# A decoder layer on one core: float16 pairs and transposing transfers in place of float32r pairs and TensorE transposes

**Profile.** The page is one execution under the profiler, slowest core; times in us unless marked ns, Lnnn a source line. Parts: engine busy times, 40 slices in busy tenths (PEclk is TensorE's granted clock), DMA queues, the critical chain, the costliest instruction groups (busy, mean ns, idle before and its releaser), DMA issues.

```text
span 729.1 us, 15114 instructions
## 1 busy us (share of the span) xinstructions
PE 697.2 (96%) x5504; PEld 609.9 (84%) x5504; DVE 642.4 (88%) x1232; ACT 486.9 (67%) x1226; POOL 248.3 (34%) x393
## 2 busy tenths in 40 slices
PE   5599999999999999999999999999999999999974
PEld 4488888888888888888888989889888888888863
DVE  6989999999999999999999999999999999998942
ACT  5667766677766677776667767666777766677742
POOL 1344333433332343333234243333334333433310
PEclk9899999999999999999999999999999999999996
DMA  8501110111111011111111111101111110111100
GB/s 268 204 8 49 49 48 24 54 57 49 55 48 42 26 55 55 48 52 51 32 35 55 55 48 48 52 22 47 55 53 50 48 47 24 54 50 43 49 7 13
DMA packets 23946, 38.86 MB, mean 53 GB/s; under 512 B 2048, under 2 KB 18896, under 8 KB 23664
## 3 DMA queue, kind: packets, MB, share of 16 engines
q1 hardware_dynamic: 23920, 38.51, 17.5%
HBM read 34.84 MB, written 3.67 MB: 53 GB/s over the span
## 4 chain that ended last, share of the span: by engine, by line
PE 89%; DVE 3%; ACT 3%; issue 2%; DMA 2%; SPq 0%; POOL 0%; POOLq 0%; DVEq 0%; ACTq 0%
PE psum L846 34%; PE psum L833 17%; PE psum L874 7%; PE psum L854 6%; PE psum L911 6%; PE psum L920 6%; PE psum L945 4%; PE psum L937 3%; PE psum L881 3%; PE psum L902 2%; DMA w_raw<-in_wv 1%; DMA w_raw<-in_w 1%; ACT qkn L743 1%; PE psum L927 1%; DVE turn_c L492 0%
## 5 line engine op out<-in xcount | busy, mean ns | idle before, releaser
L846 PE MATMUL psum<-wqkv_hi,xnT_hi 128*112 128x512 f32 x384 | 165.1, 430 | 4.8 <-DVE wqkv_lo L433 2.8
L846 PE MATMUL psum<-wqkv_lo,xnT_hi 128*112 128x512 f32 x384 | 152.3, 397 | 0.0
L846 PE MATMUL psum<-wqkv_hi,xnT_lo 128*112 128x512 f32 x384 | 131.4, 396 | 0.0
L697 ACT ACTIVATE sq<-psum 112x1024 f32<-112x1024 f32 x64 | 65.5, 1023 | 79.7 <-PE psum L846 79.7
L344 POOL TENSOR_TENSOR rstd<-ve,nhalf 112x1 f32<-112x1 f32 x96 | 55.4, 578 | 156.0 <-DVE ve L407 151.0
L351 POOL TENSOR_TENSOR rms<-ms,nhalf 112x8 f32<-112x8 f32 x64 | 106.3, 1662 | 5.0
L733 ACT ACTIVATE w_raw<-psum,rden 112x128 f32<-112x128 f32 x256 | 69.5, 384 | 45.7 <-DVE rden L519 45.7
L846 PEld LDWEIGHTS psum<-wqkv_hi,xnT_lo 128*112 128x112 f32 x384 | 67.5, 176 | 22.1
L846 PEld LDWEIGHTS psum<-wqkv_hi,xnT_hi 128*112 128x112 f32 x384 | 68.1, 177 | 21.4 <-issue 3.1
L476 DVE TENSOR_TENSOR turn_c<-psum,cos_t 112x1024 f32<-112x1024 f32 x64 | 78.1, 1220 | 6.2 <-ACT sq L697 5.6
L468 DVE TENSOR_REDUCE ss<-sq 112x4 f32<-112x512 f32 (+1 forms) x95 | 81.9, 862 | 0.0
(11 more groups left out here) (82 smaller groups left out, 1531.4 us busy)
## 6 DMA issues: line engine op xcount, KB each, us to landing
ctx_in<-in_ctx_rows SPq DMA_DIRECT2D x32, 375.0 KB
ctxT<-in_ctx_cols SPq DMA_DIRECT2D x32, 375.0 KB, 6.4
x_in<-in_x SPq DMA_DIRECT2D x32, 112.0 KB, 2.0
out_y<-y_out SPq DMA_DIRECT2D x32, 112.0 KB, 1.9
w_raw<-in_w SPq DMA_DIRECT2D x2, 1024.0 KB, 7.5
w_raw<-in_wq SPq DMA_DIRECT2D x2, 512.0 KB, 4.6
w_raw<-in_wk SPq DMA_DIRECT2D x2, 512.0 KB, 6.3
w_raw<-in_wv SPq DMA_DIRECT2D x2, 512.0 KB, 8.0
```

What stands on the lines that cost most here:

```text
L846: last = pe.matmul(ps[:, n, :], left[:, c, :], right[:, c, w, n * BANK:(n + 1) * BANK], start=c == 0 and left is xnT_hi and right is wqkv_ ...
```

**Old kernel.**

- time, median of 3: 731.43 us (731.16 to 732.57)
- profiled execution: 730.79 us, span 729.1 us
- TensorE busy: 697.2 us (96%)
- VectorE busy: 642.4 us (88%)
- ScalarE busy: 486.9 us (67%)
- GpSimd busy: 248.3 us (34%)
- DMA queue q1: 38.51 MB, 17.5% of 16 engines
- granted TensorE clock, mean: 0.986
- chain that ended last: TensorE 89%, VectorE 3%, ScalarE 3%

**Computes.**

```python
x = x + attention(layernorm(x), wq, wk, wv, wo)   # 8 heads of 128, float32
x = x + gelu(layernorm(x) @ ctx.T) @ ctx          # 375 context rows per batch
x = x + ffn(layernorm(x), w1, b1, w2, b2)         # 256 -> 1024 -> 256, 8-bit fixed point
# attention:
q, k, v = x @ wq, x @ wk, x @ wv
q, k = rope(rmsnorm(q)), rope(rmsnorm(k))
s = q @ k.T / 128                                 # causal mask
return softmax(s) @ v @ wo
```

**Modification.** The float32r halves become float16 halves everywhere. Each weight matrix is first scaled by a power of two that is worked out on the chip from its sum of squares, and the scale is taken out again in the residual sum. The high and low halves of normalised x, q, k and o now lie in row order, side by side, and one transposing transfer of the SyncE queue turns both into columns. It takes the place of TensorE's transposes for x, q, k, o and the quantised x; that of the second layer norm stays on TensorE. ScalarE scales both q and k by their root mean squares in float32 and rounds each in one pass; VectorE subtracts the rounded half at full width. GpSimd adds the two turned parts of k, which VectorE did. The order of the work on every engine is new: the pipeline spreads over seven turns, and the hardware loop is written out as 39 or 40 turns.

```diff
-        wqkv_hi = sb("wqkv_hi", [P, MC, 3, HD], F32R)
-        wqkv_lo = sb("wqkv_lo", [P, MC, 3, HD], F32R)
+        wqkv = sb("wqkv", [P, 2, MC, 3, HD], F16)
+        wo16 = sb("wo16", [P, 2, H, M], F16)
-        xnT_hi = sb("xnT_hi", [P, MC, T], F32R)
-        xnT_lo = sb("xnT_lo", [P, MC, T], F32R)
+        xn16 = sb("xn16", [T, 2, M], F16)
+        xT16 = sb("xT16", [P, 2 * MC, T], F16)
-        qkT_hi = sb("qkT_hi", [P, 2, H * T], F16)
-        qkT_lo = sb("qkT_lo", [P, 2, H * T], F16)
+        qk16 = sb("qk16", [T, 2, 2, HD], F16)
+        qkT = sb("qkT", [P, 2, 2 * H, T], F16)
+        o16 = sb("o16", [T, 2, HD], F16)
+        oT16 = sb("oT16", [P, 2 * H, T], F16)
 # SyncE
+            def transpose_xq(j):
+                sp.wait_ge(xq_done, done(j))
+                sp.dma_start_transpose(xqT[:, :, :], xq[:, :]).then_inc(xqT_landed, 16)
+            def transpose_k(j):
+                sp.wait_ge(k_lo_done, done(j))
+                sp.dma_start_transpose(qkT[:, 1], qk16[:, 1].rearrange("t l n -> t (l n)")).then_inc(kT_landed, 16)
+            def transpose_q(j):
+                sp.wait_ge(q_lo_done, done(j))
+                sp.dma_start_transpose(qkT[:, 0], qk16[:, 0].rearrange("t l n -> t (l n)")).then_inc(qT_landed, 16)
+            def transpose_o(j):
+                sp.wait_ge(o_lo_done, done(j))
+                sp.dma_start_transpose(oT16[:, :, :], o16[:, :, :].rearrange("t l n -> t (l n)")).then_inc(oT_landed, 16)
+            def transpose_x(j):
+                sp.wait_ge(xn_lo_done, done(j))
+                if j.has(1):
+                    sp.wait_ge(v1_ready, done(j.plus(-1)))
+                sp.dma_start_transpose(xT16[:, :, :], xn16[:, :, :].rearrange("t l n -> t (l n)")).then_inc(xT_landed, 16)
             def body(i):
+                c, e, f, g, i = (Batch(i - 1), Batch(i - 3), Batch(i - 4), Batch(i - 5), Batch(i - 7))
+                if c.inside(B):
+                    load_x(c)
+                if g.inside(B):
+                    load_ctx(g)
+                if i.inside(B):
+                    transpose_xq(i)
+                if e.inside(B):
+                    if e.off == 0:
+                        load_weights()
+                    transpose_k(e)
+                    transpose_q(e)
+                if f.inside(B):
+                    transpose_o(f)
+                if e.inside(B):
+                    load_ctxT(e)
+                if c.inside(B):
+                    transpose_x(c)
+                if i.inside(B):
+                    store_out(i)
 # GpSimd
+            def turn_k(j):
+                pool.wait_ge(k_cos_done, done(j))
+                pool.tensor_tensor(turn_c[:, 1, :], turn_c[:, 1, :], turn_s[:, 1, :], ALU.add).then_inc(k_turned, 1)
 # VectorE
-            def normalise_k(j):
-                dve.wait_ge(k_turned, done(j))
-                dve.wait_ge(k_rms_done, done(j))
-                dve.tensor_tensor(heads(qkn[:, 1, :]), heads(turn_c[:, 1, :]),
-                                  rms[:, 1, :].unsqueeze(2).broadcast_to([T, H, D]), ALU.mult).then_inc(k_normed, 1)
+            def split_k(j):
+                dve.wait_ge(k_hi0_done, done(j))
+                dve.tensor_tensor(qk16[:, 1, 1, :], qkn[:, 1, :], qk16[:, 1, 0, :], ALU.subtract).then_inc(k_lo_done, 1)
 # ScalarE
+            def scale_k0(j):
+                act.wait_ge(k_rms_done, done(j))
+                for h in range(0 * HH, 1 * HH):
+                    last = act.activation(qkn[:, 1, h * D:(h + 1) * D], turn_c[:, 1, h * D:(h + 1) * D],
+                                          ACT.Copy, scale=rms[:, 1, h:h + 1])
+                last.then_inc(k_normed0, 1)
+            def round_k0(j):
+                act.wait_ge(k_normed1, done(j))
+                copy(qk16[:, 1, 0, :], qkn[:, 1, :]).then_inc(k_hi0_done, 1)
 # TensorE
+            def project(w, n, dst, j):
+                for c in range(MC):
...
+                    cols = slice(n * BANK, (n + 1) * BANK)
+                    hi, lo = xT16[:, c, :], xT16[:, MC + c, :]
+                    pe.matmul(dst, hi, wqkv[:, 0, c, w, cols], start=c == 0, stop=False)
+                    pe.matmul(dst, hi, wqkv[:, 1, c, w, cols], start=False, stop=False)
+                    last = pe.matmul(dst, lo, wqkv[:, 0, c, w, cols], start=False, stop=c == MC - 1)
             def body(i):
+                b, c, d, e, f, g, h = (Batch(i - 0), Batch(i - 1), Batch(i - 2), Batch(i - 3), Batch(i - 4), Batch(i - 5), Batch(i - 6))
+                if h.inside(B):
+                    hidden_units0(h)
+                if f.inside(B):
+                    ctx_hidden(f)
+                if c.inside(B):
+                    project_v0(c)
+                if d.inside(B):
+                    scores(d)
+                if c.inside(B):
+                    project_v1(c)
+                if h.inside(B):
+                    out_units(h)
+                if e.inside(B):
+                    project_out2(e)
+                    project_out0(e)
+                    project_out3(e)
+                    project_out1(e)
+                if d.inside(B):
...
+                    weigh_values(d)
+                if b.inside(B):
...
+                    project_k(b)
...
+                    project_q(b)
+                if f.inside(B):
+                    ctx_out(f)
+                if e.inside(B):
+                    transpose_xn2(e)
+                if g.inside(B):
+                    hidden_units1(g)
```

More of the change, by code:

```diff
@@ L226, in decoder_layer @@
[L226 to L231, removed]
@@ L239, in decoder_layer @@
[L239 to L256, removed]
+        w_squared, w_summed, w_sq_done, w_root_done, w_lifted, w_lift_done = map(sem, (
+            "w_squared", "w_summed", "w_sq_done", "w_root_done", "w_lifted", "w_lift_done"))
@@ L273, in x_at @@
[L273 to L281, removed]
+            sp.dma_start(x_in[:, 0, :], x[0:1].rearrange("o t m -> (o t) m")).then_inc(x_landed[0], 16)
@@ L320, in _, with load_weights, load_x @@
-            iterations(sp, body)
+            def load_weights():
+                sp.wait_ge(w_lo_done, 3 * MC)
+                sp.dma_start(w1_raw, w1_cols).then_inc(w1_in, 16)
+                sp.dma_start(w2_raw, w2_cols).then_inc(w2_in, 16)
+            def load_x(j):
+                if j.off < 2:
+                    return
+                if j.has(4):
+                    sp.wait_ge(x2_done, done(j.plus(-4)))
+                sp.dma_start(x_in[:, j.off % SLOTS, :], x[j.at].rearrange("o t m -> (o t) m")).then_inc(x_landed[j.off % SLOTS], 16)
@@ L321, in _ @@
+            for i in range(-1, B + 7):
+                body(i)
             for s in range(SLOTS):
@@ L346, in rms_root, with root_weights @@
[L346 to L351 removed]
+            def root_weights():
+                for n in TURN:
+                    pool.wait_ge(w_sq_done, TURN.index(n) + 1)
+                    pool.tensor_tensor(w_root[:, n:n + 1], w_sq[:, n:n + 1], nhalf[:, 0:1], ALU.pow).then_inc(w_root_done, 1)
@@ new lines, in prepare_projections, with prepare_wo @@
+            def prepare_projections():
+                one, two, three = TURN[0:3]
+                bound_weights(one)
+                bound_weights(two)
+                lift_weights(one)
+                lift_weights(two)
+                split_projection(one)
+                bound_weights(three)
+                lift_weights(three)
+                split_projection(two)
+                split_projection(three)
+                dve.wait_ge(table_in, 32)
+            def prepare_wo():
+                bound_weights(3)
+                lift_weights(3)
+                split_wo()
@@ new lines, in body @@
+            def body(i):
+                a, b, c, d, e, f, g = (Batch(i + 1), Batch(i - 0), Batch(i - 1), Batch(i - 2), Batch(i - 3), Batch(i - 4), Batch(i - 5))
+                if g.inside(B):
+                    quantise_x3(g)
+                    clip_x3(g)
+                if e.inside(B):
+                    stats_x2(e)
+                if c.inside(B):
+                    split_k(c)
+                if d.inside(B):
+                    invert_sums(d)
+                if e.inside(B):
+                    normalise_x2(e)
+                if a.inside(B):
+                    stats_x(a)
+                if c.inside(B):
+                    split_q(c)
+                if a.inside(B):
+                    if a.off == 1:
+                        prepare_wo()
+                    normalise_x(a)
+                if b.inside(B):
+                    turn_sin_k(b)
+                    turn_cos_k(b)
+                if d.inside(B):
+                    split_o(d)
+                if b.inside(B):
+                    sum_squares_k(b)
+                    turn_cos_q(b)
+                    turn_sin_q(b)
+                if g.inside(B):
+                    clip_hidden1(g)
+                if f.inside(B):
+                    if f.off == 0:
+                        clip_weights(0)
+                        clip_weights(1)
```

(197 more changed lines are left out.)

947 lines of the change are left out of this document (365 added, 582 removed).

**After the run.** Faster: a run takes 5.1% less time than it did.

The changed kernel takes 696.17 us (median of four runs, 691.35 to 703.31) where the kernel before took 731.42: a ratio of 0.9493, with a 95% interval of 0.9444 to 0.9543, 35 us less. The run of 703.31 us was a slow one and is left out of the ratio. Its profiled execution took 696.64 us, with a span of 694.9 us.

What follows compares the result with a forecast made beforehand. TensorE at about 18.7 us per batch, with VectorE and ScalarE within about one microsecond, was taken to give 19.7 us per batch, 630 us in all; with about 65 us of filling and draining, 695 us, range 665 to 785.

Steps and rivals of the forecast that it cites:

- TensorE without its 28 transposes at 18.7 us per batch: TensorE's steady work per batch: 28 transposes leave it, 2.7 us less, so it falls to about 18.7 us.
- 19.7 us per batch: Steady part: three engines within about one microsecond, orders fitting all three lose some, so 19.7 us per batch, 630 in all.
- 65 us of filling and draining: Start and end: seven stages for four and weights summed and scaled first, growing from 45 to about 65 us.
- That TensorE set the pace before: Steady part of the kernel before: back-to-back matmuls on TensorE set the pace, 21.40 us per batch.
- 28 transposes at 1.54 us for 16: TensorE: 16 transposes for q and k, 8 for o, 4 for x and its quantised form go, 2.7 us per batch.
- That the projections gain nothing from float16: Projections on TensorE: float32r at 0.23 us for 512 columns and 16-bit at 0.11 for 256 run at the same rate.
- VectorE 17.6 and ScalarE 17.7 us per batch: Work per batch: VectorE falls from 20.1 to about 17.6 us, ScalarE rises from 15.2 to near 17.7.
- The strongest way to a slower kernel: DMA queue: transposing transfers at a quarter of 300 GB/s would make a batch about 24 us, the kernel about 840 us.
- Its milder form: Loads: a late x, which has one buffer, costs 2 us more per batch and gives 760 us.

**Why the prediction was right in its total and wrong in two terms that cancelled.**

It said 695 us: TensorE without its 28 transposes at 18.7 us per batch, VectorE and ScalarE near it, hence 19.7 us per batch, and 65 us of filling and draining. Measured were 696.17 us. That the change pays because TensorE loses its transposes while VectorE also gets lighter is borne out. That the total came within 2 us is luck: the time per batch was put 1.0 us too high, 33 us over 32 batches, and the rest 32 us too low.

**What the gain comes from.** A steady turn went from 21.39 to 18.67 us, 2.72 us for each of 32 batches, which is 87 us; 52 of them were given back in filling, draining and a few long turns. The cause is that both engines of the old limit were relieved together: TensorE from 21.39 to about 17.9 us of work per turn, by the transposes (2.7 us) and the cheaper float16 products (0.8 us), and VectorE from 19.62 to 17.21 us, by one addition for k that moved to GpSimd and the normalising of k that moved to ScalarE. Neither half is enough. With 20 of the transposes left out of the kernel before, and nothing else changed, the turn was 20.84 us and the kernel took 719.25 us, only 12 us less. With the addition for k put back on VectorE in the kernel after the turn was 20.42 us and the kernel took 732.70 us: no gain. With 28 transposes added to the kernel after the turn was 20.60 us and the kernel took 746.41 us.

**That TensorE set the pace before**: right as the chain showed it, but it was followed closely. The prediction gave VectorE 20.1 us per batch; that second limit is one reason why the transposes alone bring so little, and it was right to count VectorE's relief as a condition.

**28 transposes at 1.54 us for 16, 2.7 us per batch**: right. Thirty of them at one place took 2.88 us.

**That the projections gain nothing from float16**: wrong. The step rounded 0.2325 us for 512 columns in float32r to 0.23, and 0.109 us for 256 columns of another 16-bit product to 0.11, and called the rates the same; unrounded, its own rows were 7% apart. In the same shape a float16 product takes 0.2155 us (12 in 2.58 us from 427.27 to 429.86), as these starts on TensorE's timeline show, and a product of the output projection starts 0.109 us after the one ahead of it where it was 0.117 before. That is 36 x 0.017 + 24 x 0.008 = 0.8 us per batch. TensorE's work came to 21.4 - 2.7 - 0.8 = 17.9 us per turn, not 18.7. The kernel with 28 transposes added says the same: TensorE was full there, and 20.60 - 2.7 is 17.9 us. (The 18.33 us of busy time in an ordinary turn are more, as they hold time in which TensorE was slowed by waits.)

```profile
427.27 0.38 PE L915 MATMUL psum<-wqkv,xT 128*112 128x512 f16 x1
427.49 0.38 PE L916 MATMUL psum<-wqkv,xT 128*112 128x512 f16 x1
427.70 0.38 PE L914 MATMUL psum<-wqkv,xT 128*112 128x512 f16 x1
```

**VectorE 17.6 and ScalarE 17.7 us per batch**: near. Over the whole run they have 568.4 / 32 = 17.8 and 561.3 / 32 = 17.5 us. ScalarE's sum named the rounding over 1024 columns and gave it no price; the total bears that out.

**19.7 us per batch, one microsecond of it lost because the orders of three full engines do not fit**: too high by one microsecond, the first of the two mis-sized terms. The order of the new kernel loses 1.5 us against VectorE's 17.21 us of busy time, and the turn is 18.67 us. What it loses are mainly two waits of VectorE, 0.6 and 0.7 us, for roots that GpSimd takes, because GpSimd's addition of one column ahead of each root is held for 1.08 us behind a VectorE instruction with two SBUF inputs. When an instruction that reads PSUM was put in the place of that instruction ahead of the second root, the addition took 0.19 us and that wait went, though another of 1.55 us came and the turn grew to 19.56 us; for the first root it was not tried. TensorE, which the prediction expected to be the floor, is not what holds the turn: with one product in three of the output projection left out the turn stayed 18.67 us and the time 695.02 us.

**65 us of filling and draining**: too low, the second mis-sized term. 694.9 - 32 x 18.67 = 97 us. About 13 of these are late loads of x: with x loaded a turn earlier into eight slots the kernel took 682.88 us. The other 84 us stand against 44 before. At the start the first projection begins at 17.2 us (8.4 before), as the weights are summed and scaled first, and one early turn takes 24.1 us; at the end 63.6 us pass after the last addition of turned halves on VectorE (42.1 before), which is the longer pipeline. From 24 to 92 us the mean granted clock was also between 0.70 and 0.88 from turn to turn, where in the kernel before it was 0.79 from 24 to 36 us and 1.00 from there to 92 us. No run parts these shares.

**The strongest way to a slower kernel, transposing transfers at a quarter of the rate of plain loads, 24 us per batch and 840 us**: it did not come. A transfer for q or k, 448 KB, lands 4.9 us after its issue in the median, one for o 4.0 and one for x 2.4 us; the core's DMA engines are busy 71% of a steady turn and no transfer stands in the chain of an ordinary turn. The Trainium skill, Advanced Engine Details and Errata, section "X-Bar Transpose (TRN2)", says that transposing transfers are as fast as plain ones. By this trace the queue moved 198 GB/s at a DMA share of 0.91 in a stretch of mostly such transfers (376.2 to 378.6 us), less than the 290 GB/s at 0.81 of the plain loads in the first 12 us of the kernel before; the two differ, and the measurement decides. **Its milder form, a turned x that is late by 2 us in every batch**, did come, but in another place: not the transposed x but the load of the raw one is late, in four turns of the steady part, and it costs 13 us in all.

**What to carry to other kernels.**

Where two engines are within 10% of each other, the relief of one shows at most the distance to the other: count both, and expect a change that relieves one alone to give a fraction (here 0.55 us of a distance of 1.8). VectorE and GpSimd are not two independent engines: the length of a GpSimd instruction has to be read beside what VectorE runs at that moment, and a small GpSimd step that VectorE waits for should not follow a wide VectorE instruction with two SBUF inputs, unless moving it opens a longer wait elsewhere, as it did here (24 us). A deeper pipeline and work ahead of the first product have a price of their own, here together 40 us for 32 batches; and a load that now and then comes late is cheaply given more slots and an earlier issue, here 13 us.

**What the runs showed of the hardware that was not expected.**

- Less work on VectorE made the kernel slower: with 1.07 us of sums left out per turn the turn went from 18.67 to 19.28 us, and GpSimd's busy time in it from 13.43 to 14.04 us for the same work. By whole times, 701.24 against 696.17 us, the difference is hardly clear of the spread.
- The hold goes both ways. A 112x256 subtraction of VectorE with two SBUF inputs took 1.01 us instead of 0.41 while GpSimd masked (0.98 us). GpSimd's addition of two 112x1024 tiles took 2.35 us in the first turn, where VectorE ran a reduction and a product that reads PSUM, and 3.27 us in the steady turns, where it began beside a subtraction with two SBUF inputs.
- A float32r product of 112x512 takes 0.2325 us and a float16 one 0.2155 us, at the full granted clock.
- SyncE itself is held by a transposing transfer: its issue took 1.19 us for x and between 1.3 and 4.7 us for q and k, where that of a plain transfer for x or the result took 0.3 us.
